# Moving the causal mask of the first attention pass from VectorE's maximum into a second, accumulating matmul

**Trace summary.** One profiled execution on the slowest core, in us unless ns is written; L12 is line 12 of the kernel. 1 busy time (PEld: TensorE's weight loads), 2 busy tenths in 40 slices (PEclk: granted clock), 3 DMA queues, 4 the chain that ended last, 5 costly groups with the idle time before them and its releaser, 6 DMA issues.

```text
span 1947.4 us, 39726 instructions
## 1 busy us (share of the span) xinstructions
PE 1786.4 (92%) x11407; PEld 947.6 (49%) x11407; DVE 1200.1 (62%) x4108; ACT 1039.2 (53%) x2143; POOL 562.3 (29%) x654
## 2 busy tenths in 40 slices
PE   4899999999879999997999999999989999996798
PEld 2233333333334444443677777777734444443476
DVE  4888888888378888884222222222288898883334
ACT  1366666666636666765333433334346666664332
POOL 5112232213144445532100000000335455522022
PEclk9899999999979999999999999999989999997799
DMA  3821223331133333330000000000333333320232
GB/s 90 197 51 35 63 52 66 66 66 33 35 66 67 68 66 66 67 67 2 1 1 1 0 0 0 0 0 0 65 67 67 67 66 78 72 51 1 77 104 58
DMA packets 74538, 97.40 MB, mean 50 GB/s; under 512 B 11296, under 2 KB 65023, under 8 KB 69759
## 3 DMA queue, kind: packets, MB, share of 16 engines
q1 hardware_dynamic: 73726, 93.39, 21.6%
q0 software_dynamic: 640, 2.10, 0.4%
HBM read 54.79 MB, written 39.85 MB: 49 GB/s over the span
## 4 chain that ended last, share of the span: by engine, by line
PE 79%; DVE 6%; issue 5%; DMA 4%; SPq 3%; ACT 2%; POOL 1%; DVEq 0%; ACTq 0%; POOLq 0%
PE bank L1557 14%; PE bank L1564 14%; PE bank L1449 14%; PE bank L1464 14%; PE bank L1438 11%; PE bank L1405 4%; PE bank L1354 2%; DVE row_max L1054 2%; DMA stacks<-shift 1%; SPq L392 1%; PE bank L1425 1%; ACT work L788 1%; PE bank L1383 1%; DMA k_parts_dram<-k_parts 1%; PE bank L1369 1%
## 5 line engine op out<-in xcount | busy, mean ns | idle before, releaser
L788 ACT ACTIVATE work<-bank 128x512 f32<-128x512 f32 (+3 forms) x1536 | 675.0, 492 | 406.7 <-PE bank L1449 391.8
L1438 PE MATMUL bank<-stacks 112*128 112x512 bf16 (+3 forms) x1536 | 496.5, 336 | 42.9 <-DVE row_max L1051 15.0
L1051 DVE CUSTOM_DVE_ANT_0 bank<-bank,mask_q 128x512 f32<-128x512 f32 (+3 forms) x1024 | 479.7, 510 | 86.8 <-PE bank L1438 73.8
L1449 PE MATMUL bank<-stacks 128*128 128x512 bf16 (+3 forms) x1536 | 491.7, 334 | 36.9 <-ACT work L788 21.0
L1054 DVE TENSOR_REDUCE row_max<-bank 128x1 f32<-128x512 f32 x512 | 326.5, 681 | 76.1 <-PE bank L1438 73.1
L1449 PEld LDWEIGHTS bank<-stacks 128*128 128x128 bf16 x1536 | 152.5, 102 | 401.5 <-ACT work L788 305.5
L1464 PE MATMUL bank<-work,Vt 128*32 128x512 f32 (+3 forms) x3072 | 329.2, 500 | 7.1 <-ACT av_sb L794 3.0
L903 ACT ACTIVATE work<-bank,cols 128x512 f32<-128x512 f32 x256 | 176.0, 687 | 286.6 <-PE bank L1557 282.8
L1564 PEld LDWEIGHTS bank<-w_sb,work 128*128 128x128 f32 x2560 | 296.1, 192 | 26.5 <-issue 25.4
L1564 PE MATMUL bank<-w_sb,work 128*128 128x128 f32 x2560 | 299.3, 275 | 0.0
L1224 DVE SCALAR_TENSOR_TENSOR yr<-bank,combine,yr 128x128 f32 (+1 forms) x256 | 72.1, 344 | 343.9 <-PE bank L1564 343.9
(11 more groups left out here) (186 smaller groups left out, 1386.7 us busy)
## 6 DMA issues: line engine op xcount, KB each, us to landing
stacks<-q_parts_dram SPq DMA_DIRECT2D x48, 384.0 KB, 6.0
stacks<-k_parts_dram SPq DMA_DIRECT2D x48, 384.0 KB, 5.5
q_parts_dram<-q_parts SPq DMA_DIRECT2D x48, 192.0 KB, 2.8
w_sb<-in_L_ffn_e_w_dram SPq DMA_DIRECT2D x32, 256.0 KB, 3.0
q_parts_dram<-q_parts SPq DMA_DIRECT2D x48, 128.0 KB, 2.8
stacks<-shift SPq DMA_DIRECT2D x384, 2.0 KB
k_parts_dram<-k_parts SPq DMA_DIRECT2D x32, 192.0 KB, 5.2
k_parts_dram<-k_parts SPq DMA_DIRECT2D x32, 128.0 KB, 4.7
```

The source lines that it names most:

```text
L788: act.activation(probs(ph, step)[:, n, :], bank_k(ph, u)[:, 0:w], ACT.Exp, scale=SCALE).then_inc(s["exp_done"], 1)
L1051: dve.tensor_tensor_reduce(bank_q(ph, v)[:, 0:w], bank_q(ph, v)[:, 0:w], mask_q[:, S - w:S], 1.0, NEG, ALU.add, ALU.max, row_max[:, at:at ...
L1438: pe.matmul(bank_q(ph, v)[:, 0:w], Qs[q][h % 2][0:SHIFT_ROW, h // 2, c * P:(c + 1) * P], Ks[q][0:SHIFT_ROW, h // 2, 0:w], start=True, stop ...
L1449: pe.matmul(bank_k(ph, u)[:, 0:S - lo], Ks[q][:, h // 2, c * P:(c + 1) * P], Qs[q][h % 2][:, h // 2, lo:S], start=True, stop=True).then_in ...
```

**Old kernel.**

- measured time, median of 3: 1951.95 us
- span of the profiled execution: 1947.4 us
- TensorE busy: 1786.4 us (92%)
- VectorE busy: 1200.1 us (62%)
- ScalarE busy: 1039.2 us (53%)
- GpSimd busy: 562.3 us (29%)
- chain that ended last, TensorE's share: 79%
- the same, VectorE's share: 6%

**Computes.**

```python
def _attn(x, wq, wk, wv, wo, bq, bk, bv, bo):
    q = (x @ wq + bq).reshape(Bb, T, H, hd).transpose(0, 2, 1, 3)
    k = (x @ wk + bk).reshape(Bb, T, H, hd).transpose(0, 2, 1, 3)
    v = (x @ wv + bv).reshape(Bb, T, H, hd).transpose(0, 2, 1, 3)
    att = jnp.einsum('bhqd,bhkd->bhqk', q, k) * hd ** (-0.5)
    causal = jnp.tril(jnp.ones((T, T), bool))
    att = jnp.where(causal, att, -jnp.inf)
    att = jax.nn.softmax(att, axis=-1)
    y = jnp.einsum('bhqk,bhkd->bhqd', att, v).transpose(0, 2, 1, 3).reshape(Bb, T, C)
    return y @ wo + bo
for l in range(L):
    x = x + _attn(_ln(x, ln1_w[l], ln1_b[l]), ...)
    h = _ln(x, ln2_w[l], ln2_b[l])
    moe = _token_moe if l % 2 == 0 else _seq_moe
    x = x + moe(h, ...)
```

**Modification.** In the causal layers the first pass now issues two matmuls into the same bank: the scores as before, left open, and then the identity times a 128 x 128 bf16 triangle (0 or -1e30), accumulated onto the last 128 columns. VectorE takes a plain maximum, as it does in the attention without a mask. The mask tile shrinks from 128 x 512 f32 to 128 x 128 bf16.

```diff
-        mask_q = sb("mask_q", [P, S])
+        mask_q = sb("mask_q", [P, P], BF16)
...
-            select(mask_q[:, S - P:S], [[-1, P]], ALU.is_ge, NEG, 0, 1)
+            select(mask_q[:, :], [[-1, P]], ALU.is_ge, NEG, 0, 1)
...
-                    if ph.causal:
-
-                        dve.sem_inc(s_own_dve, 1)
-                        dve.tensor_tensor_reduce(bank_q(ph, v)[:, 0:w], bank_q(ph, v)[:, 0:w], mask_q[:, S - w:S], 1.0, NEG,
-                                                 ALU.add, ALU.max, row_max[:, at:at + 1]).then_inc(s["max_done"], 1)
-                    else:
-                        dve.tensor_reduce(row_max[:, at:at + 1], bank_q(ph, v)[:, 0:w], AX_X, ALU.max)\
-                            .then_inc(s["max_done"], 1)
+                    dve.tensor_reduce(row_max[:, at:at + 1], bank_q(ph, v)[:, 0:w], AX_X, ALU.max)\
+                        .then_inc(s["max_done"], 1)
...
-                    pe.matmul(bank_q(ph, v)[:, 0:w], Qs[q][h % 2][0:SHIFT_ROW, h // 2, c * P:(c + 1) * P],
-                              Ks[q][0:SHIFT_ROW, h // 2, 0:w], start=True, stop=True).then_inc(s["scores_q"], 1)
+                    ins = pe.matmul(bank_q(ph, v)[:, 0:w], Qs[q][h % 2][0:SHIFT_ROW, h // 2, c * P:(c + 1) * P],
+                                    Ks[q][0:SHIFT_ROW, h // 2, 0:w], start=True, stop=not ph.causal)
+                    if ph.causal:
+                        ins = pe.matmul(bank_q(ph, v)[:, w - P:w], identb[:, :], mask_q[:, :], start=False, stop=True)
+                    ins.then_inc(s["scores_q"], 1)
```

**Predicted.** The prediction took TensorE to be close to its limit in the causal layers, busy 95.76 of 100 us. Its sum was 1952 + 31 (added matmuls) - 20 (shorter maxima) = 1963 us, range 1932 to 1990.

**After the run.** The edit cost 0.79% of the run time.

The changed kernel takes 1967.67 us (median of 4 runs, 1965.9 to 1968.99), against 1950.55 us for the kernel before (median of 4, one run more than the three told of above). The ratio is 1.0079, 95% interval 1.0061 to 1.0097: slower by 15 us by the ratio, 17 us by the medians.

The account below looks back on a forecast made before the run.

Parts of the forecast that it names:

- The price of a slot: Causal layers: each added 128-column matmul with its weight load takes TensorE 0.06 us, 61 us for 1024.
- TensorE's term: Causal layers: wide steps hide the added matmuls, narrow ones pay, half of the units: 512 x 0.06 = +31 us.
- VectorE's term: Causal first pass: shorter maxima give back about a third of the 66.4 us of weight-load waits, -20 us.
- some 80 us less VectorE time: Causal maxima: at most 0.16 us saved per unit, half of that on average, some 80 us of VectorE time.
- The other side: Wide steps: VectorE paces more, nearly all 66.4 us of waits go, half the addition absorbed: about 1923 us; faster by over 0.5%: 0.23.

**Why the prediction was right, and which step of it was not.**

**The main cause.** TensorE sets the pace of the causal layers, and the change gives it 1024 more matmuls to relieve an engine that was seldom waited for. With the added matmul alone the kernel took 1976.2 us, 25 us over the kernel before (ratio 1.0127, 1.011 to 1.0144). With the plain maximum alone it took 1935.92 us, 13 us less (ratio 0.9932, 0.9913 to 0.9952). The difference, 12 us, is within the intervals the measured cost of the change, 15 us (ratio 1.0079, 1.0061 to 1.0097). The forecast was 1963 us, the measured time 1967.67 us.

**The price of a slot was right.** The prediction took 0.06 us for one 128-column matmul with its weight load, from two neighbours in the trace before. In the trace after, the scores, the added matmul behind them and the matmul behind that start at 712.13, 712.19 and 712.25 us, 0.06 us apart, even though the added one accumulates into the bank just written. Reading the 0.22 us that the profile gives as one matmul's duration would have given 1024 x 0.22 = 225 us. The Trainium skill, "TensorE: Matmul & The Clock Gate", section "Back-to-back issue gap", puts such pairs of load and matmul at about 81 ns each in a sustained stream, and the gap of an isolated matmul of 128 columns at about 56 ns. The trace has about 60 ns, near the lower of the two, and the measurement decides.

**TensorE's term, +31 us, was right in its main part.** It was half of 61 us, on the ground that the wide steps (512 and 384 columns) wait for VectorE and hide the addition, while the narrow ones (256 and 128) pay it all. Measured is 25 us. With the added matmul alone a 512- and a 384-column step together grew by 0.06 us and a 256- and a 128-column step by 0.36 us, where 0.48 us of slots were added to each pair. So the wide steps do hide nearly all, and the narrow ones pay three quarters and not the whole. The waits behind it were only in part those named: in the wide steps 0.19 us of what was hidden had been waits for exponentials, 0.10 us waits for maxima and 0.14 us waits before the small matmuls and projections. One of these last, with its wait, before (in the kernel before L1438 is the scores of the first pass, L1425 the output projection):

```profile
758.10 0.38 PE L1449 MATMUL bank<-stacks 128*128 128x512 bf16 x1
758.32 0.38 PE L1438 MATMUL bank<-stacks 112*128 112x512 bf16 x1
758.79 1.16 PE L1425 MATMUL bank<-wo_sb,yT 128*128 128x128 f32 x8
```

And with the added matmul alone (L1441 the scores, L1444 the triangle, L1427 the projection):

```profile
624.11 0.38 PE L1441 MATMUL bank<-stacks 112*128 112x512 bf16 x1
624.33 0.22 PE L1444 MATMUL bank<-mask_b,identb 128*128 128x128 bf16 x1
624.38 1.11 PE L1427 MATMUL bank<-wo_sb,yT 128*128 128x128 f32 x8
```

Before, the projection starts 0.47 us behind scores that need 0.22 us; with the triangle between them it starts 0.27 us behind. The waits view of the kernel before puts such waits of the projection down to VectorE, to its copy of the shift (7.2 us in 14 waits), so part of this stock too was VectorE's. The prediction read only the waits for maxima and left out the larger stock for exponentials (305.5 us at the weight loads of the second pass, 274.3 us with the matmul added).

**VectorE's term, -20 us, was too large, and this is the step that failed.** It was a third of the 66.4 us that TensorE's loads waited for masked maxima. The plain maximum gives back 13 us alone, and 9 us beside the added matmul (ratios 1.0127 and 1.0079). Two things were wrong in it. First, the forecast used the same waits twice, once to hide the added matmuls of the wide steps and once as a gain. The added matmul alone leaves the two wide steps at 5.61 us (5.55 before), the plain maximum alone shortens them to 5.37 us, and both together make 5.51 us, where the full gain on top of 5.61 us would make 5.43 us; the narrow steps gain nothing from it (5.82 us with the added matmul, with either maximum). With the change made in the wide steps alone the kernel took 8 us more (ratio 1.0042, 1.0025 to 1.0059), not 10 less as I then expected.

Second, the estimate of some 80 us less VectorE time was about twice too high: VectorE's busy time, which leaves overlaps out, fell by 37 us (1200.1 to 1163.2). The 0.31 us between two masked maxima over 128 columns was not their shortest spacing; 60 of 168 neighbours were 0.20 to 0.25 us apart, and plain ones are 0.20 us apart. From its start to that of its accumulator read a masked maximum took 0.22, 0.38, 0.52 and 0.62 us at 128, 256, 384 and 512 columns (medians), and plain ones start 0.20, 0.33, 0.46 and 0.60 us ahead of the next instruction where nothing holds it. That is 0.02 us saved per maximum at the narrowest and widest and 0.05 us at the two between, some 35 us for 256 units of each width, which agrees with the 37 us. The separate accumulator read of each masked maximum looked like 137 ns to be won 1024 times, 140.6 us in all:

```profile
713.38 0.73 DVE L1051 CUSTOM_DVE_ANT_0 bank<-bank,mask_q 128x512 f32<-128x512 f32 x1
714.03 0.14 DVE L1051 DVE_READ_ACCUMULATOR2_ANT row_max<- 128x1 f32 x1
714.03 0.41 DVE L1073 COPY shift<-bank 8x512 bf16<-8x512 bf16 x1
```

Here the next instruction starts together with the read, and so does the next masked maximum behind most of those over 512, 384 and 256 columns, so the read costs next to nothing. The Trainium skill, "VectorE: DVE Perf Modes", section "Two Vector instructions with no wait between them", says that an operation which writes out its accumulator is two instructions; the trace agrees, with 1024 reads beside 1024 masked maxima.

**The other side did not happen.** The way to a faster kernel was that nearly all of the 66.4 us of waits would go and other stalls would take in half of the addition. The second half of this came true (25 of 61 us paid). Of the weight loads' waits for maxima 35 us went from the records, but shortening VectorE's work was worth only 13 us at the end: with the plain maximum alone the waits for exponentials rose from 305.5 to 317.8 us.

**The two misses.** The two terms came out as 25 and -13 where the forecast had 31 and -20. Both were 6 to 7 us too large and cancelled, which is luck: the sum, +11, stands near the +12 of the separate runs, and somewhat under the +15 to +17 of the change.

**Not the later start of the maximum.** A rival cause would be that each maximum starts 0.06 us later. Then TensorE would wait longer for maxima, but with the added matmul alone its weight loads waited 45.0 us for them and not 66.4. With a second copy of the triangle's matmul the kernel took 2003.74 us, 39 us more than with one, although VectorE was by then idle 110.6 us waiting for that matmul. Slack in VectorE did not take it in, so what is paid is mainly TensorE's time. It costs more than the first copy alone did (25 us), which fits that the waits are used up: those for exponentials fell on, from 280.8 to 250.8 us, and the two wide steps, 0.06 us longer with the first copy alone, grew by 0.24 us with the second. Whether a few of the 15 us come from the later maxima was not told apart.

**Open: a pause.** The work of each causal layer goes in 128 steps of four units, and in the 48th and 49th every kernel pauses. These two steps took 15.6 us for both layers together before, 20.4 us after, 16.6 us with the plain maximum alone, and 21.4 to 23.6 us in the other kernels with a triangle matmul. So a few microseconds of each measured cost may belong to this place and not to slots and waits. These are single executions, and the cause was not tested.

**What to carry to other kernels.**

Before moving work to an engine, price it by the spacing of neighbours in the trace and not by the duration of one, and do the same for what is removed: here both durations overstated the price (0.22 against 0.06 us, and 0.14 us against next to none). For a spacing take the shortest of many neighbours, as a single pair can lie (0.31 us, where 0.20 us also occurred). Then count all waits that the receiving engine has near the place, not just those for the engine that is relieved: they are a stock that takes in part of the first addition and less of the next (25 us paid of the first 61, 39 of the second). Count each wait once, either as a place that hides the addition or as something that the relief gives back. And average steps over whole layers, since one pause in a sample of some 30 steps moves their mean by 0.1 us and more.

**What the runs showed of the hardware.**

A matmul that accumulates onto 128 columns of the bank that the matmul just ahead of it wrote, with another set of weights, keeps the spacing of 0.06 us, also where the one ahead is an accumulation onto the very same columns. The timeline of TensorE with the triangle's matmul doubled:

```profile
713.41 0.22 PE L1435 MATMUL bank<-mask_q,identb 128*128 128x128 bf16 x1
713.47 0.22 PE L1436 MATMUL bank<-mask_q,identb 128*128 128x128 bf16 x1
```

The second copy starts 0.06 us after the first (58 ns in the median of 1022 such pairs).
